# Two transformer layers in one program block, with the second layer's first tiles placed among the first layer's last feed-forward blocks

**Profile.** How to read it: one execution, slowest core, us unless ns; L and a number is a source line. 1 busy time by engine, 2 the same in 40 slices (tenths; PEclk the granted TensorE clock), 3 DMA queues, 4 the chain that set the end, 5 groups by cost and what they waited for, 6 DMA issues and landing times. The chain is left out here.

```text
span 891.8 us, 20141 instructions
## 1 busy us (share of the span) xinstructions
PE 801.6 (90%) x7712; PEld 427.9 (48%) x7712; DVE 657.3 (74%) x1310; ACT 587.4 (66%) x1317; POOL 327.8 (37%) x287
## 2 busy tenths in 40 slices
PE   5868898999999999999989779999998689999987
PEld 2324433333323333334338446666755256666755
DVE  6768889899989999999404767877643467877643
ACT  4653475878668888888894377776742377776641
POOL 4420000000000000000004899999334798898331
PEclk9975889899969999999999999999999799999999
DMA  6000000000000000000007011111400011111101
GB/s 191 1 1 2 2 2 2 1 2 3 1 1 3 1 2 2 1 2 2 3 1 260 13 33 38 38 41 32 134 10 1 12 38 35 44 35 37 36 20 36
DMA packets 26531, 24.96 MB, mean 28 GB/s; under 512 B 12442, under 2 KB 19908, under 8 KB 26180
## 3 DMA queue, kind: packets, MB, share of 16 engines
q1 hardware_dynamic: 26436, 23.67, 9.7%
HBM read 12.13 MB, written 1.05 MB: 15 GB/s over the span
## 5 line engine op out<-in xcount | busy, mean ns | idle before, releaser
L678 DVE TENSOR_REDUCE max_part<-ps 128x1 f32<-128x512 f32 (+3 forms) x640 | 342.9, 603 | 24.7 <-PE ps L555 12.1
L634 ACT ACTIVATE probs<-ps 128x512 f32<-128x512 f32 (+3 forms) x640 | 289.5, 550 | 64.5 <-PE ps L571 36.2
L555 PE MATMUL ps<-k_stack,q_stack 48*128 48x512 bf16 (+3 forms) x640 | 165.7, 374 | 6.0 <-DVE max_part L678 2.0
L571 PE MATMUL ps<-q_stack,k_stack 50*128 50x512 bf16 (+3 forms) x640 | 165.1, 366 | 6.6 <-DMA q_stack<-max_rows 5.0
L586 PE MATMUL ps<-probs,v_rows 128*32 128x512 f32 (+3 forms) x1280 | 154.1, 554 | 2.6 <-ACT early L640 1.6
L661 POOL CAST max_high<-max_neg 128x16 bf16<-128x16 f32 x16 | 3.1, 196 | 366.6 <-DVE max_neg L685 366.6
L1416 POOL TENSOR_TENSOR norms_l<-norms_l,minus_half 128x16 f32<-128x16 f32 x32 | 93.8, 2930 | 2.7
L555 PEld LDWEIGHTS ps<-k_stack,q_stack 48*128 48x128 bf16 x640 | 48.9, 97 | 91.0 <-DVE max_part L678 43.8
L571 PEld LDWEIGHTS ps<-q_stack,k_stack 50*128 50x128 bf16 x640 | 47.7, 95 | 89.6 <-DVE max_part L678 38.5
L1493 DVE TENSOR_TENSOR early<-ps,xpos_tab 128x512 f32<-128x512 f32 x64 | 41.5, 687 | 64.1 <-PE ps L1098 53.6
L1408 POOL TENSOR_TENSOR early<-early 128x1024 f32<-128x1024 f32 x32 | 75.5, 2360 | 19.5 <-DVE early L1480 19.5
(11 more groups left out here) (120 smaller groups left out, 1319.1 us busy)
## 6 DMA issues: line engine op xcount, KB each, us to landing
v_shifted<-v_l SPq DMA_DIRECT2D x62, 130.0 KB, 2.3
early<-in_rope SPq DMA_DIRECT2D x4, 512.0 KB, 8.1
xpos_tab<-in_xpos SPq DMA_DIRECT2D x2, 1024.0 KB, 6.5
wqkv<-in_wqkv SPq DMA_DIRECT2D x2, 768.0 KB, 7.6
xpos_tab<-in_xpos SPq DMA_DIRECT2D x2, 768.0 KB, 9.7
x_rows<-in_x SPq DMA_DIRECT2D x4, 256.0 KB, 3.8
q_stack<-max_rows SPq DMA_DIRECT2D x64, 2.0 KB
early<-xa SPq DMA_DIRECT2D x32, 32.0 KB
```

Source lines behind the costliest of these rows:

```text
L555: mm = pe.matmul(dst, qs[own(par), pair, t // TPB, t % TPB * P:(t % TPB + 1) * P], ks[own(par), pair, c, 0:keys], start=True, stop=not diag)
L571: mm = pe.matmul(dst, ks[own_with_max(par), pair, kt // TPB, kt % TPB * P:(kt % TPB + 1) * P], qs[own_with_max(par), pair, q, off:BLK], st ...
L634: act.activation(probs[:, s % DEPTH, j // 2, par, 0:BLK - off], ps[:, plan.slot_bank[plan.score_slot[s][j]], 0:BLK - off], ACT.Exp, scale= ...
L678: dve.tensor_reduce(mpart[:, t % 2, 2 * par + pair % 2, c:c + 1], ps[:, plan.unit_bank[n], 0:width(n)], X_AXIS, ALU.max).then_inc(s_smr, 1)
```

**Timings so far.**

- median of the runs: 896.66 us (895.35 to 896.98)
- the profiled execution, its own time: 893.65 us
- its span: 891.8 us
- mean granted TensorE clock: 0.955
- TensorE busy: 801.6 us, 90%
- VectorE busy: 657.3 us, 74%
- ScalarE busy: 587.4 us, 66%
- GpSimd busy: 327.8 us, 37%

**Task.**

```python
def _layer(x, wqkv, qs, ksc, wo, lg, lb, w1, b1, w2, b2):
    h = shift_token(x)                     # second half of the channels one token later
    q, k, v = split(h @ wqkv, 3)           # 8 heads of 64
    q, k = l2norm(q) * qs, l2norm(k) * ksc
    q, k = rotary_xpos(q, k)
    o = local_attention(q, k, v)           # window 64, softmax over 128 keys
    x = x + o @ wo
    h = layernorm(shift_token(x)) * lg + lb
    a, g = split(h @ w1 + b1, 2)           # 341 each
    return x + (a * gelu(g)) @ w2 + b2

x = x + attention(layernorm(x))            # before the two layers
x = x + layers(layernorm(x))               # _layer twice
```

**Modification.** Both layers' programs run in one block. On TensorE, ScalarE and VectorE each layer is a generator; the first layer's program advances the second's by a step at given places. So `turn_x(0)` follows the hidden chunks of feed-forward block 1, the projection of tile 0 those of block 2, the projection of tile 1 comes inside block 3, and the first projection of tile 2 ahead of the last `project_down`. The hidden chunks, the gate and other buffers get memory of their own; the keys move to a ring of four tiles. GpSimd scales the second layer's tables ahead of the last `deviation_shifted` rather than between the residual sums. ScalarE computes one exponential on a spare column after the last `gelu` of the first layer.

The diff without changes of indentation, cut to its core:

```diff
-        "kT": sb("k_t", [P, INNER // P, WIN + S]),
+        "kT": sb("k_t", [P, INNER // P, WIN + RING * P]),
+        "hid": sb("hidden", [P, 2, len(HCH), BLK]),
+        "gate": sb("gate", [P, 2, BLK]),
+        "spare": sb("spare", [P, 1]),
...
-    for layer in range(LAYERS):
-        with ExitStack() as part:
-            run_layer(nc, part, a, keep, w, layer, out, close if layer == 0 else None)
+    first = layer_programs(nc, ctx, a, keep, w, 0, out, close, None)
+    second = layer_programs(nc, ctx, a, keep, w, 1, out, None, first)
+    def one_into_other(engine, name):
+        following = second[name](engine, None)
+        for _ in first[name](engine, following):
+            pass
+        for _ in following:
+            pass
+    with nc.Block() as block:      # sync and gpsimd: first, then second
...
     def x_bank(b):
-        return OB if b == 0 and not close else VB
+        return QK if b == 0 and prior else VB
     def turns_x(i):
-        return i // TPB + 1 if i % TPB == 1 and i // TPB + 1 < NB else 0
+        return i // TPB + 1 if i % TPB == (2 if prior else 1) and i // TPB + 1 < NB else 0
...
     def turn_x(b):
+            if prior:
+                pe.wait_ge(prior["x"], b + 1)
+                if b == 0:
+                    pe.wait_ge(prior["out copied"], T)
     def project(t, i):
+            if prior and t == 0 and i == 1:
+                pe.wait_ge(prior["normed copied"], T)
     def turn(t, i):
+                if prior and t == 0:
+                    pe.wait_ge(prior["product"], C * NB)
     def values(t):
+            elif prior:
+                pe.wait_ge(prior["x"], NB)
...
         turn_x(0)
+        yield
...
         for i in range(ROUNDS):        # TensorE; ScalarE and VectorE yield after rounds 0 and 1
             if i < T:
                 project(i, 0)
+            if i == LAG_T:
+                yield
             if 0 <= i - LAG_T < T:
                 turn(i - LAG_T, 0)
             if i < T:
                 project(i, 1)
+            if i < LAG_T:
+                yield
...
         hidden(1, 2)
+        if following:
+            next(following)            # TensorE: turn_x(0); ScalarE: copy_h(0)
         hidden(2, 0)
         project_down(1)
         hidden(2, 1)
         turn_normed((12, 13, 14, 15))
         hidden(2, 2)
+        if following:
+            next(following)            # projection of tile 0
         hidden(3, 0)
         project_down(2)
+        if following:
+            next(following)            # projection of tile 1
         hidden(3, 1)
         hidden(3, 2)
+        if following:
+            next(following)            # project(2, 0)
         project_down(3)
...
     def copy_k(t):
-            at = WIN + t * P
+            at = WIN + t % RING * P
+            if t % RING == RING - 1 and t + 1 < T:
+                act.activation(kT[:, :, 0:WIN], ps[:, VB, :].rearrange("p (n q) -> p n q", q=P)[:, :, WIN:P],
+                               ACT.Copy)
...
         gelu(3, 2)
+        if not last:
+            act.activation(w["spare"][:, :], half[:, 0:1], ACT.Exp)
...
         deviation_shifted(2)           # GpSimd
+        if not last:
+            pool.wait_ge(s_s, 4 * (T - RING + 1))
+            pool.memset(kT[:, :, 0:WIN], 0.0)
+            pool.wait_ge(s_tab, 32)
+            for b in range(NB):
+                for i in range(2):
+                    scale_table(pool, w, layer + 1, i, slice(TPB * b, TPB * (b + 1))).then_inc(s_scaled, 1)
         deviation_shifted(3)
...
         product(2, 2)                  # VectorE
+        if following:
+            next(following)            # plain_part, exchange, sums of tile 0
         product(3, 0)
         add_down(2)
+        if following:
+            next(following)            # the same of tile 1
         product(3, 1)
         product(3, 2)
         add_down(3)
```

More of the change, by code:

```diff
@@ L902, in layers, with _ @@
              "picked": s_pick, "divided": s_on, "copied": s_ontc, "added": s_yadd}
-    for layer in range(LAYERS):
-        with ExitStack() as part:
-            run_layer(nc, part, a, keep, w, layer, out, close if layer == 0 else None)
+    first = layer_programs(nc, ctx, a, keep, w, 0, out, close, None)
[7 more added lines that the diff above has]
+    with nc.Block() as block:
+        @block.sync
+        def _(sp):
+            first["sync"](sp)
+            second["sync"](sp)
+        @block.tensor
+        def _(pe):
+            one_into_other(pe, "tensor")
+        @block.scalar
+        def _(act):
+            one_into_other(act, "scalar")
+        @block.gpsimd
+        def _(pool):
+            first["gpsimd"](pool)
+            second["gpsimd"](pool)
+        @block.vector
+        def _(dve):
+            one_into_other(dve, "vector")
 def scale_table(pool, w, layer, i, tiles):
@@ L934, in run_layer @@
     turned = (early[:, 0:2, BLK:2 * BLK], early[:, 2:4, BLK:2 * BLK])
[L936 to L942, removed]
+    norm, sub, pT, o, oT, nmax, rden, stat = (w[n] for n in ("norms", "sub", "pT", "o", "oT", "nmax", "rden", "stat"))
     QK, VB, SC, PA, OB = 0, 2, 3, 5, 6
@@ L1008, in run_layer @@
     FIRST_FFN = T + LAG_P - 1
-    with nc.Block() as block:
-        @block.sync
-        def _(sp):
-            if close:
[L1014 to L1081, removed]
-                at = WIN + t * P
[L1083 to L1110, removed]
-                if t >= 1:
-                    pe.wait_ge(s_e, 2 * HH * t)
-                rows = [slice(HALF * par, HALF * (par + 1)) for par in range(2)]
@@ new lines, in sync, with shift_values, shift_tokens @@
+    def sync(sp):
+        if close:
+            close["sync"](sp)
+        def shift_values(t):
+            if t >= 2:
+                sp.wait_ge(s_vs[t % 2], 32 * (t // 2))
+            sp.wait_ge(s_vc, t + 1)
+            sp.dma_start(vs[WIN:P, t % RING, :, :], v[0:WIN, t % RING, :, :]).then_inc(s_vs[t % 2], 16)
+            if t + 1 < T:
+                sp.dma_start(vs[0:WIN, (t + 1) % RING, :, :], v[WIN:P, t % RING, :, :]).then_inc(s_vs[t % 2], 16)
+        def shift_tokens(t):
+            if t >= 2:
+                sp.wait_ge(s_hs[t % 2], 48 * (t // 2))
+            if t >= HS:
+                sp.wait_ge(s_ht, t - HS + 1)
+            else:
+                sp.wait_ge(s_t, 2 * min(T, t + LAG_T))
+            sp.wait_ge(s_xa, t + 1)
+            half = slice(D // 2, D)
+            before = xa[P - 1:P, t - 1, half] if t else hT[0:1, 0:WIN]
+            sp.dma_start(tile_of(t)[:, 0:D // 2], xa[:, t, 0:D // 2]).then_inc(s_hs[t % 2], 16)
+            sp.dma_start(tile_of(t)[1:P, half], xa[0:P - 1, t, half]).then_inc(s_hs[t % 2], 16)
+            sp.dma_start(tile_of(t)[0:1, half], before).then_inc(s_hs[t % 2], 16)
+        for i in range(ROUNDS):
+            if 0 <= i - LAG_T < T:
+                shift_values(i - LAG_T)
+            if 0 <= i - LAG_O < T:
+                shift_tokens(i - LAG_O)
+            if i == T and not last:
+                sp.wait_ge(s_plain, 2 * T)
+                sp.wait_ge(s_turned, 2 * T)
+                for n in range(2):
+                    sp.dma_start(w["tab"][:, n, :, :, :], a["xpos"][n]).then_inc(s_tab, 16)
+        if last:
+            for b in range(NB):
+                sp.wait_ge(s_x, b + 1)
+                sp.dma_start(out[b * BLK:(b + 1) * BLK, :].rearrange("(t p) c -> p t c", p=P),
+                             x[:, TPB * b:TPB * (b + 1), :]).then_inc(s_store, 16)
+            sp.wait_ge(s_store, 16 * NB)
@@ new lines, in tensor, with turn_x, project, turn @@
+    def tensor(pe, following):
+        if close:
+            close_step = close["tensor"](pe)
+        def turn_x(b):
+            if b >= 1:
+                pe.wait_ge(s_vc, TPB * (b - 1) + (1 if prior else 0))
+            if close:
+                pe.wait_ge(close["xs"], TPB * (b + 1))
+            if prior:
+                pe.wait_ge(prior["x"], b + 1)
+                if b == 0:
+                    pe.wait_ge(prior["out copied"], T)
+            for j in range(TPB):
+                mm = pe.transpose(ps[:, x_bank(b), j * P:(j + 1) * P], xs[:, TPB * b + j, :], ident[:, :])
+            mm.then_inc(s_tx, 1)
+        def project(t, i):
+            if i == 0:
+                pe.wait_ge(s_h, 2 * (t // TPB + 1))
+                if t >= 1:
+                    pe.wait_ge(s_sq, 2 * t)
+                    pe.wait_ge(s_turned, 2 * t)
+                    pe.wait_ge(s_plain, 2 * t)
+                if t > LAG_O:
+                    pe.wait_ge(s_otc, t - LAG_O)
+            elif t > LAG_O:
+                pe.wait_ge(s_xa, t - LAG_O)
+                if turned_in(t - 1):
+                    pe.wait_ge(s_htc, turned_in(t - 1)[-1] + 1)
+            if prior and t == 0 and i == 1:
+                pe.wait_ge(prior["normed copied"], T)
+            at = WIN + t * P
+            mm = pe.matmul(ps[:, QK + i, :], hT[:, at:at + P], w["wqkv"][:, layer, i * INNER:(i + 1) * INNER],
+                           start=True, stop=True)
```

(347 more changed lines are left out.)

613 lines of the change are left out of this document (165 added, 448 removed).

**Forecast.** The prediction took one chain at the layer boundary as the limit, GpSimd setting the pace after it; 896.7 less 12.7 us, with the small terms about cancelling, gave 884.0 us, between 880.5 and 888.5 in 8 of 10 cases.

**Outcome.** Faster: a run takes 1.6% less time than it did.

The changed kernel takes 880.99 us (median of 4 runs, 880.62 to 882.77) against 896.00 us (4 runs, 895.24 to 896.98): ratio 0.9836, 95% interval 0.9818 to 0.9854, or some 15 us less.

The account below looks back on a forecast made before the run.

Parts of the forecast that it names:

- GpSimd sets the pace after the boundary: At the start of the second layer's attention: GpSimd, busy 11.63 of 12 us, sets the pace at 7.58 us a tile.
- The first rotation comes at about 681: Among the last feed-forward blocks: otherwise idle GpSimd can rotate tile 0 at about 681 instead of 695.42.
- The last down projection ends 4.8 us later: End of the first layer's feed-forward: added VectorE work and five projections move this end to about 692.4, 4.8 us later.
- From tile 0's turn to the third rotation takes some 5.6 us: Start of the second layer: the third rotation waits for turns and 2.6 us of products, not GpSimd, starting at about 698.
- So the third rotation comes 12.7 us earlier: Second layer's third tile: its rotation starts at about 698 against 710.70, 12.7 us earlier.
- From there both kernels go at the same pace: From the second layer's third rotation on: both kernels equally fast, so the 12.7 us lead stays.
- A warmer clock, the early table load and the missing block boundary give perhaps 1 us: Around the layer boundary: these three gain perhaps 1 us; extra key copies and the later feed-forward cost about as much.
- Moving the table scaling keeps the residual sums in time: First layer's end: table scaling moves to an idle stretch of GpSimd, so the residual sums are not delayed; no size given.
- The other side, a stalled and cold feed-forward ending at 899: Last feed-forward blocks: TensorE stalls, clock falls to 0.77, blocks stretch 15 us rather than 5, ending about 899; slower: 0.03.

**Why the prediction was right, and where its terms were off.**

The forecast was 884.0 us, faster; measured were 881.0 us, faster. **The main cause is the one it named:** GpSimd is the slowest engine of the second layer's first six tiles: before the change it started one every 7.6 us without a pause, having stood idle for 17.2 us ahead of the first, while the first layer's feed-forward ended and the second layer's chain filled. With two tiles' projections and table products put among the last feed-forward blocks, it starts them there. A rotation here is GpSimd's sum of a tile's two rotary products, the first of its steps for that tile. From the first layer's last rotation to the second layer's last, the trace shows 199.4 us before and 184.1 after. With only the interleaving taken out of the changed kernel it took 895.2 us, a ratio of 1.0002 to the kernel before, and that distance was 199.3 us.

- *GpSimd sets the pace after the boundary, so tiles rotated earlier are time won.* Right. The distance falls in steps with what is advanced: 199.3 us with nothing, 194.9 with the transposition of the second layer's first 512 tokens alone, 189.6 with tile 0 too, 184.1 with tile 1 and the first projection of tile 2. The runs agree in order: 895.2, 893.4, 889.3 and 881.0 us. In the trace before the change, tile 1's products were ready at 701.28, and its rotation began at 703.12, when GpSimd had ended tile 0. With tile 0 alone GpSimd is idle for 6.3 us after it; the second tile fills that hole.
- *The first rotation comes at about 681.* It came at 680.33. As this execution was 1.1 us late by then, that is 679.2 on the forecast's scale, 1.8 sooner than forecast.
- *The last down projection ends 4.8 us later, for 3.87 us of VectorE work twice and five projections.* Mis-sized. After the change it started 64.93 us behind the first layer's last rotation, before the change 61.82, so 3.1 later. VectorE's work hardly delayed it: TensorE waited 0.76 us for the last product, where before the change it had waited 1.56. What it cost was about TensorE's own added work, 1.7 us for each tile, less idle time filled: the distance was 61.9 us with nothing advanced, 61.9 with the transposition of x alone, 63.2 with tile 0 too. The transposition and the fifth projection fell into waits that were there before.
- *From tile 0's turn to the third rotation takes some 5.6 us (692.4 to 698).* Mis-sized as well: 4.6 us (691.64 to 696.26). TensorE came straight from the feed-forward at a granted clock of 1.00 (692 to 706; 0.77 before the change), and the turn of tile 0 took 0.60 us instead of 1.12. That the clock is what made this stretch shorter than forecast is likely, but no run separates it.
- *So the third rotation comes 12.7 us earlier.* This is where the whole difference lies: measured in the same way it came 15.5 us earlier (72.3 against 87.9), 2.8 more than the sum, 1.7 of them from the down projection and 1.0 from the turns. The runs moved by 15.0.
- *From there both kernels go at the same pace.* Right: from the third rotation to the last it is 111.6 us before and 111.7 after, so the last one is 15.4 us earlier. But GpSimd sets that pace for six tiles only. After them TensorE is the slowest engine in both kernels, busy 64.0 us of 65 before and 63.9 after, and a tile takes some 8.9 us. The lead is kept there, not enlarged.
- *A warmer clock, the early table load and the missing block boundary give perhaps 1 us, and the extra key copies and the later feed-forward take about as much.* The first three were small, as forecast: 1.0, 0.4 and nothing. With nothing advanced but TensorE kept busy through the gap, its clock there went from 0.50 to 1.00 and the distance fell by 1.0 us, while the time of the runs did not fall (896.8 us). Without the spare exponential the distance grew by 0.4 us (882.0 us). The Trainium skill, "ScalarE: Activation LUTs", section "What ACT_TABLE_LOAD costs", states about 1283 ns for a load and a drain of about 1380 ns with it. The trace agrees on the load, 1.28 us; no such drain shows: in the kernel without the spare exponential the last copy before the load ends at 700.43, the load starts at 700.45 and the exponentials at 701.74, right at its end. The measurement decides. The missing boundary brought the first rotation 1.4 us forward, and nothing was left of that at the last one. The key copies cost nothing that shows: from the first layer's first rotation to its last it is 130.38 us with them and 130.45 in the kernel before, which has none.
- *Moving the table scaling keeps the residual sums in time.* It wasn't needed: with the scaling back between the sums the kernel took 881.0 us and the distance was 184.1.
- *The other side, a stalled and cold feed-forward ending at 899,* did not come: the granted clock between 674 and 700 was 1.00, and TensorE was busy for 23.3 us of these 26.

That the runs moved by 15.0 us where the distance moved by 15.4 is in part luck: the two profiled executions differ by 12.6 us in span and not by 15, and executions of the kernel before, taken beside the variants, went from 892.9 to 899.3 us.

What stays open: executions differ by some us in stages that no variant changed. That with tile 0 alone the runs kept only about 5 us (a ratio of 0.9947) of the 10 that the trace shows at the last rotation is put down to that for the profiled execution only. No run changed GpSimd's own work, so that it sets the pace of the first tiles is read from the traces. They also show a second chain that is as slow: in the changed kernel what ended last between 700 and 714 ran through TensorE, VectorE and ScalarE and not through GpSimd, with a tile's exponentials at 704.13 and the next tile's at 711.77, 7.64 us apart. A faster GpSimd alone may therefore gain little there; that wasn't tried.

**What to carry to other kernels.**

Where a pipeline is filled anew at a stage boundary, ask which engine sets the pace of its first rounds and what that engine does in the stage before; if it is idle there, feed it as many tiles as its idle time holds, since one tile may only move the hole behind itself. When pricing work inserted into in-order queues, charge each engine only what its own queue lacks in idle time: the second engine's work may vanish in waits that were there already. When runs move by less than executions scatter, measure between two instructions on either side of the change in one trace.

**What the runs showed of the hardware.**

- The same stage does not get the same clock in each execution. In the last feed-forward the same matmuls follow the same wait of 2.11 to 2.13 us. In three of the eight profiled executions (the kernel before, the one with nothing advanced, the one without the spare exponential) the granted clock over the 5 us from their start was 1.00, and from the last rotation to the end it took 69.5 to 69.6 us. In the other five (the changed kernel, only x's turn advanced, tile 0 too, TensorE kept busy, table scaling put back) it was 0.66, and the end took 71.2 to 71.3 us. That is 1.7 us, although no variant changed that stage. The execution without the exponential was the shortest of all (877.2 us) for this reason and because its first layer's last rotation came 2.6 us sooner than in the changed kernel's.
- TensorE at half clock for a whole stretch (0.50 between 700 and 712, against 1.00 when it was kept busy) cost about 1 us up to the last rotation and nothing in the time of the runs (895.2 against 896.8 us). GpSimd was busy for 11.7 and 11.8 of these 12 us. A low clock in a profile is no loss by itself.
